# Layer 1 of a feature-interaction network: all four chunks in float32r passes through one product bank in PSUM

## What was changed

All four chunks of layer 1 are split into a high and a low part; no plain chunk remains. Products 0 to 2 of a tile go to a new PSUM bank, `z_bank`, and product 3 to `x_bank`; the bank is found by leaving the a groups two banks instead of three. Product 0 is made two tiles ahead. The squares of four tiles are made at once from a DMA-loaded tile and are copied into the stack by DMA. The sum of layer 2 and the folds, which DVE read from SBUF alone, are first copied by ACT into `z_bank` (for the sum with its relu). At the start ten and five warming matmuls are added. The tower's weights are loaded and split some tiles earlier, and the tower uses four banks in turn.

```diff
-BANKS = 3
+A_BANKS, D_BANKS = 2, 3
-SPLIT = (0, 3)
-PLAIN = (1, 2)
 Z0_AT, HI0_AT, LO0_AT = 13, 15, 15
-Z_AT, HI3_AT, LO3_AT, SQUARE_AT, STACK_AT = (0, 2, 3), 5, 5, (7, 8), 8
-L1_AT = {6: 0, 7: 1, 8: 2, 9: 3, 10: 4}
-P_AT, P_LO_AT, SUM1_AT, BASE_AT, SUM2_AT = 11, 11, 12, 13, 9
-FOLD1_AT, FOLD2_AT = (6, 7), (10, 14)
-TURN_TILE, TURN_AT = TPB - 3, (2, 11)
-KEEP_AT = (1, 2, 4, 10)
+Z_AT, HI_AT, LO_AT = (0, 3, 6), (2, 5, 8), (2, 5, 8)
+L1_AT = {4: (0,), 6: (1,), 9: (2,), 11: (3, 4)}
+P_AT, P_LO_AT, SUM1_AT, BASE_AT, SUM2_AT = 12, 12, 1, 13, 11
+FOUR = 4
+SQUARES_TILE, SQUARES_AT, FIRST_SQUARES_AT = FOUR - 2, 7, 3
+FOLD_AT, FOLD2_TILE, FOLD1_TILE = (7, 9), 1, 3
+TURN_TILE, TURN_AT, TURN_OUT_AT = TPB - 3, (8, 11), (10, 12)
+KEEP_AT = (1, 4, 9, 10)
+WARM_MATMULS = 10
...
+        def product_place(t, k):
+            if t == 0:
+                return spread_bank[0][k]
+            if t == 1:
+                return xb[:, 1, k + 1, :]
+            return x_bank[:, :] if k == CHUNKS - 1 else z_bank[:, :]
...  ACT
             def high_part(t, k):
-                place = spread_bank[k] if t == 0 else l1_bank[:, :] if k == 0 else x_bank[:, :]
-                nc.scalar.activation(z_hi[:, SPLIT.index(k), :], place, ACT.Copy).then_inc(z_hi_ready, 1)
-            def square(t, step):
...
+                nc.scalar.activation(z_hi[:, k, :], product_place(t, k), ACT.Copy).then_inc(z_hi_ready, 1)
+            def square_four(n, t):
+                act.wait_ge(four_in, 16 * (n + 1))
...
+                nc.scalar.activation(z_bank[:, :], x_four[:, :], ACT.Square).then_inc(four_squared, 1)
...
+                nc.scalar.activation(sq_hi[:, :], x_four[:, :], ACT.Square).then_inc(four_squared, 1)
+            def relu_layer2(t):
+                act.wait_ge(pool_summed, pool_steps(t, POOL_OPS))
+                act.wait_ge(z_lo_ready, CHUNKS * (t + 3) - 1 if t + 2 < T else CHUNKS * T)
...
+                nc.scalar.activation(z_bank[:, :], a_part[:, t % 2, :, :].rearrange(flat), ACT.Relu).then_inc(relued, 1)
...  DVE
             def products(t, k):
...
-                if k in PLAIN:
-                    wait(dve, l1_done, t)
-                    to = z[:, PLAIN.index(k), :]
...
+                    if k == CHUNKS - 1:
+                        dve.wait_ge(z_ready, CHUNKS * t + k)
+                    else:
+                        dve.wait_ge(z_lo_ready, CHUNKS * t + k if k else CHUNKS * (t - 1) + CHUNKS - 1)
+                        if k == 0:
+                            wait(dve, combined, t - 2)
...
+                nc.vector.tensor_tensor(product_place(t, k), one, other, ALU.mult).then_inc(z_ready, 1)
             def sum_layer2(t):
-                dve.wait_ge(pool_summed, pool_steps(t, POOL_OPS))
-                new = a_part[:, t % 2, :, :].rearrange(flat)
+                if t + 1 < T:
+                    dve.wait_ge(relued, t + 1)
+                    new = z_bank[:, :]
...  TensorE
-                if k in PLAIN:
-                    pe.wait_ge(z_ready, CHUNKS * t + k + 1)
-                    i = PLAIN.index(k)
-                    nc.tensor.matmul(l1_bank[:, :], w0[:, i, :], z[:, i, :], start=first, stop=False)
-                elif k in SPLIT:
...
+                if k < CHUNKS:
+                    pe.wait_ge(z_lo_ready, CHUNKS * t + k + 1)
+                    nc.tensor.matmul(l1_bank[:, :], w0h[:, k, :], z_hi[:, k, :], start=k == 0, stop=False)
+                    nc.tensor.matmul(l1_bank[:, :], w0l[:, k, :], z_hi[:, k, :], start=False, stop=False)
+                    nc.tensor.matmul(l1_bank[:, :], w0h[:, k, :], z_lo[:, k, :], start=False, stop=False)
...
-                    wait(pe, a_scaled, n + 1 - BANKS)
+                    wait(pe, a_scaled, n + 1 - A_BANKS)
...
-                    wait(pe, d_added, n + 1 - BANKS)
+                    wait(pe, d_added, n + 1 - D_BANKS)
```

More of the change, by code:

```diff
@@ L58 @@
 POOL_OPS = 3 * DG + 2
[L59 to L63, removed]
+SPLIT_HIGH_AT = {(T - 6, 14): (0,), (T - 5, 14): (1,), (T - 4, 14): (2,), (T - 3, 14): (3,), (T - 2, 14): (4, 5),
+                 (T - 2, 15): (6,), (T - 1, 0): (7,), (T - 1, 2): (8,), (T - 1, 3): (9,), (T - 1, 5): (10,),
+                 (T - 1, 7): (11,)}
+SPLIT_LOW_AT = {(T - 5, 4): (0,), (T - 4, 4): (1,), (T - 3, 4): (2,), (T - 2, 4): (3,), (T - 1, 1): (4,),
+                (T - 1, 6): (5,), (T - 1, 9): (6,)}
+SPLIT_LOW_NEEDS = (1, 2, 3, 4, 7, 11, 12)
+WEIGHTS_WITH = T - 5
+FEATURES2_AT, TURN_FEATURES_AT = 12, 4
 H1, H2, DENSE = 512, 256, 16
@@ L91, in build_cin_tower @@
         xb = sb("xb", [P, 2, CHUNKS + 1, C])
[L92 to L95, removed]
+        x_four = sb("x_four", [FOUR * F, C])
+        sq_hi = sb("sq_hi", [FOUR * F, C], F32R)
+        sq_lo = sb("sq_lo", [FOUR * F, C], F32R)
+        z_hi = sb("z_hi", [P, CHUNKS, C], F32R)
+        z_lo = sb("z_lo", [P, CHUNKS, C], F32R)
         z_stack = sb("z_stack", [3 * F, 2, C], F32R)
@@ L138, in build_cin_tower @@
         wt2_sb = e_ring[:, 0:TPB, :].rearrange(flat).rearrange("p (k n) -> p k n", n=H2)
+        feat1h, feat1l, feat2h, feat2l = (part[:, at:at + 2, :].rearrange(flat) for part in (z_hi, z_lo) for at in (0, 2))
         feat1_cols = feat1[:, :, :].rearrange(flat)
-        d_bank = [ctx.enter_context(nc.psum_tensor(f"d_bank{i}", [P, HG, N], F32)) for i in range(BANKS)]
-        a_bank = [ctx.enter_context(nc.psum_tensor(f"a_bank{i}", [P, HG, N], F32)) for i in range(BANKS)]
+        d_bank = [ctx.enter_context(nc.psum_tensor(f"d_bank{i}", [P, HG, N], F32)) for i in range(D_BANKS)]
+        a_bank = [ctx.enter_context(nc.psum_tensor(f"a_bank{i}", [P, HG, N], F32)) for i in range(A_BANKS)]
         l1_bank = ctx.enter_context(nc.psum_tensor("l1_bank", [P, C], F32))
         x_bank = ctx.enter_context(nc.psum_tensor("x_bank", [P, C], F32))
[L146 to L149, removed]
+        z_bank = ctx.enter_context(nc.psum_tensor("z_bank", [P, C], F32))
+        whole_banks = [*(bank_[:, :, :].rearrange(flat) for bank_ in (*d_bank, *a_bank)),
+                       l1_bank[:, :], x_bank[:, :], z_bank[:, :]]
+        first_turn = (z_bank[:, :], d_bank[FIRST_BANK][:, :, :].rearrange(flat))
+        early = [bank_[:, :, :].rearrange(flat) for bank_ in (a_bank[0], d_bank[0], a_bank[1], d_bank[1])]
+        spread_bank = (early, [*early[1:], x_bank[:, :]])
+        tower_bank = (early[2], z_bank[:, :], x_bank[:, :], early[0])
+        def product_place(t, k):
[4 more added lines that the diff above has]
+            return x_bank[:, :] if k == CHUNKS - 1 else z_bank[:, :]
         def rolled(t, c):
@@ L184, in build_cin_tower @@
         x_rows_out = sem("x_rows_out")
+        four_in = sem("four_in")
+        stacked = [sem("stacked0"), sem("stacked1")]
         loaded = [sem("loaded0"), sem("loaded1")]
@@ L208, in build_cin_tower @@
         stack_ready = sem("stack_ready")
+        four_squared = sem("four_squared")
+        four_split = sem("four_split")
+        relued = sem("relued")
         l1_done = sem("l1_done")
@@ L237, in group_no, with a_no, d_no @@
             return PAIRS * t + at
-        def bank_no(t, at):
-            return (group_no(t, at) + FIRST_BANK) % BANKS
+        def a_no(t, at):
+            return group_no(t, at) % A_BANKS
+        def d_no(t, at):
+            return (group_no(t, at) + FIRST_BANK) % D_BANKS
         def pool_steps(t, k):
@@ L246, in all_gathered, with folds_in, fold_no, turns_in @@
             return 16 * (F * (b // 2 + 1) - (0 if b % 2 else EARLY))
-        def turned_before(t):
-            n, at = divmod(t - 1, TPB)
-            return min(2 * BT, 2 * (n + 1) + (1 if at == TURN_TILE else 2 if at > TURN_TILE else 0)) if t else 2
+        def folds_in(t):
+            if t > TPB and t % TPB == FOLD2_TILE:
+                return t // TPB - 1, 2
+            if t > TPB and t % TPB == FOLD1_TILE:
+                return t // TPB - 1, 1
+            return None
+        def fold_no(b, layer, step):
+            return 4 * b + (0 if layer == 2 else 2) + step + 1
+        def turns_in(t):
+            return t % TPB == TURN_TILE and t // TPB + 1 < BT
+        def squares_in(t):
+            if t == 0:
+                return 0
+            return (t + 2) // FOUR if t % FOUR == SQUARES_TILE and t + 2 < T else None
         def kept(t):
@@ L290, in load @@
                 par = t % 2
-                sp.wait_ge(stack_ready, t - 1)
+                sp.wait_ge(z_lo_ready, CHUNKS * (t - 1))
+                if t == 2:
+                    sp.wait_ge(squared, 2)
                 sp.wait_ge(x_rows_out, 128 * (t // TPB + 1))
@@ L295, in load, with load_four, stack, load_weights @@
                     sp.dma_start(xb[:, par, k + 1, :], rolls(4 * k + 1, 4, 1, t)).then_inc(loaded[par], 16)
-            write_x_rows(0)
-            for t in range(2, T):
+            def load_four(n):
+                wait(sp, four_squared, 2 * n)
+                sp.wait_ge(x_rows_out, 128 * (FOUR * n // TPB + 1))
+                cols = x_rows[0:F, bass.ds(FOUR * n * C, C)]
```

(249 more changed lines are left out.)

96 lines of the change are left out of this document (38 added, 58 removed).

## The computation

```python
e = jnp.stack([tbl_f[ids[:, f]] for f in range(32)], axis=1)      # (1024, 32 fields, 32 dims), 32 tables
# two interaction layers, filters (1, 32*32, 128) and (1, 32*128, 128)
prev, outs = e, []
for W in (filter_0, filter_1):
    z = jnp.einsum('bhd,bmd->bhmd', e, prev).reshape(b, h * m, d)
    prev = jax.nn.relu(jnp.einsum('bpd,pn->bnd', z, W[0]))
    outs.append(prev)
z = jnp.sum(jnp.concatenate(outs, axis=1), axis=-1)               # (1024, 256)
h = jnp.concatenate([z, dense_ctx], axis=1)
h = jnp.maximum(h @ W_top1 + b_top1, 0.0)
h = jnp.maximum(h @ W_top2 + b_top2, 0.0)
y = h @ W_top3
```

## Baseline

| | before |
|---|---|
| time, median of 3 runs | 1720.63 us (1719.99 to 1722.26) |
| the profiled execution: time, span | 1721.52 us, 1719.5 us |
| TensorE clock granted | 1.00 |
| PE busy in the span | 1663.9 us (97%) |
| DVE busy | 1546.8 us (90%) |
| ACT busy | 1407.3 us (82%) |
| POOL busy | 1496.5 us (87%) |
| PE busy between 120 and 1680 us (1560 us) | 1555.83 us |
| PE busy between 0 and 60 us | 14.72 us |
| PE share of the chain that ended last | 95% |

### Profiler output for the unedited kernel

How to read it: one execution, slowest core, us unless ns; L and a number is a source line. 1 busy time by engine, 2 the same in 40 slices (tenths; PEclk the granted TensorE clock), 3 DMA queues, 4 the chain that set the end, 5 groups by cost and what they waited for, 6 DMA issues and landing times.

```text
span 1719.5 us, 28370 instructions
## 1 busy us (share of the span) xinstructions
PE 1663.9 (97%) x7072; PEld 1315.5 (77%) x7072; DVE 1546.8 (90%) x4820; ACT 1407.3 (82%) x4605; POOL 1496.5 (87%) x1158
## 2 busy tenths in 40 slices
PE   0999999999999999999999999999999999999998
PEld 0777877877877877787777787787787778778775
DVE  2799989999999999999999999999999999999894
ACT  4788888888878888888888888888888888888894
POOL 7799998999989989999989999999998997787782
PEclk9999999999999999999999999999999999999999
DMA  3311221212211121111221122121211112111100
GB/s 76 80 48 58 55 74 53 65 49 67 65 51 48 65 74 48 60 62 37 83 65 47 52 61 74 47 64 58 64 60 58 49 55 80 45 49 62 58 1 1
DMA packets 66945, 97.52 MB, mean 57 GB/s; under 512 B 8602, under 2 KB 25530, under 8 KB 66779
## 3 DMA queue, kind: packets, MB, share of 16 engines
q1 hardware_dynamic: 58586, 91.49, 15.3%
q0 software_dynamic: 8192, 4.21, 2.9%
HBM read 89.38 MB, written 6.30 MB: 56 GB/s over the span
## 4 chain that ended last, share of the span: by engine, by line
PE 95%; POOL 2%; ACT 2%; issue 1%; DVE 0%; DMA 0%; DVEq 0%; ACTq 0%
PE d_bank L827 14%; PE a_bank L827 13%; PE a_bank L828 13%; PE a_bank L829 13%; PE d_bank L829 13%; PE d_bank L828 13%; PE l_bank L809 6%; POOL landing L333 2%; PE l_bank L813 2%; PE l_bank L814 2%; PE l_bank L815 2%; PE l_bank L818 1%; ACT scaled L432 1%; PE a_bank L921 1%; PE a_bank L910 0%
## 5 line engine op out<-in xcount | busy, mean ns | idle before, releaser
L432 ACT ACTIVATE scaled<-a_bank,e_ring 128x128 f32<-128x128 f32 x4096 | 1168.5, 380 | 242.2 <-PE a_bank L829 235.2
L691 DVE SCALAR_TENSOR_TENSOR mixed<-d_bank,e_ring,scaled 128x128 f32<-128x128 f32 x4096 | 1128.6, 346 | 108.8 <-ACT scaled L432 106.0
L337 POOL TENSOR_TENSOR pair<-mixed 128x512 f32<-128x512 f32 x512 | 660.3, 1304 | 121.6 <-DVE mixed L691 106.8
L827 PE MATMUL a_bank<-w1h,p_hi 128*128 128x512 f32 x1024 | 452.2, 442 | 0.0
L827 PE MATMUL d_bank<-w1h,p_hi 128*128 128x512 f32 x1024 | 402.3, 393 | 4.2 <-DVE mixed L691 4.2
L828 PE MATMUL a_bank<-w1l,p_hi 128*128 128x512 f32 x1024 | 399.8, 390 | 0.0
L829 PE MATMUL a_bank<-w1h,p_lo 128*128 128x512 f32 x1024 | 399.7, 390 | 0.0
L829 PE MATMUL d_bank<-w1h,p_lo 128*128 128x512 f32 x1024 | 399.2, 390 | 0.0
L828 PE MATMUL d_bank<-w1l,p_hi 128*128 128x512 f32 x1024 | 398.9, 390 | 0.0
L337 POOL TENSOR_TENSOR a_sum<-pair 128x512 f32<-128x512 f32 x256 | 343.3, 1341 | 20.1
L333 POOL DMA_INDIRECT landing<-in_tbl,ids_all x256 | 254.4, 994 | 46.8 <-issue 14.9
(11 more groups left out here) (135 smaller groups left out, 1092.7 us busy)
## 6 DMA issues: line engine op xcount, KB each, us to landing
xb<-x_rows SPq DMA_DIRECT2D x310, 256.0 KB
landing<-in_tbl,ids_all POOLq DMA_INDIRECT x256, 3.1
x_rows<-x_t SPq DMA_DIRECT2D x32, 128.0 KB
x_rows<-x_t SPq DMA_DIRECT2D x32, 64.0 KB
landing<-in_wt SPq DMA_DIRECT2D x1, 512.0 KB, 6.4
e_ring<-in_wt SPq DMA_DIRECT2D x1, 512.0 KB, 11.3
mixed<-in_w_pairs SPq DMA_DIRECT2D x1, 256.0 KB, 3.3
mixed<-in_w_swapped SPq DMA_DIRECT2D x1, 256.0 KB, 2.9
```

Source lines behind the costliest of these rows:

```text
L337: nc.gpsimd.tensor_tensor(out_, in0, in1, ALU.add).then_inc(pool_summed, 1)
L432: last = nc.scalar.activation(scaled[:, at % (2 * HALF), h * N:(h + 1) * N], a_bank[bank_no(t, at)][:, h, :], ACT.Copy, scale=e_ring[:, t ...
L691: last = nc.vector.scalar_tensor_tensor(out=mixed[:, slot, cols], in0=d_bank[bank_no(t, at)][:, h, :], scalar=e_ring[:, t % (2 * TPB), fie ...
L827: nc.tensor.matmul(o, p_hi[:, par, cols], hi, start=True, stop=False)
```

## Timing with the edit

Run time went up by 2.9%.

| | before | after |
|---|---|---|
| time, median | 1720.31 us (1718.77 to 1722.26, 4 runs) | 1770.92 us (1767.40 to 1771.66, 4 runs) |
| ratio after / before, 95% interval | | 1.0293 (1.0280 to 1.0307) |
| span of the profiled execution | 1719.5 us | 1769.8 us |
| mean TensorE clock granted | 1.000 | 0.981 |
| PE busy, 120 to 1680 us | 1555.83 us | 1499.22 us |

The change made the kernel 2.9% slower, about 50 us. Not because TensorE has more to do: its busy time fell from 1663.9 to 1658.2 us. It stands idle for about 61 us of the 1560 us in the middle, where it stood idle for 4 us before.

A forecast was written before the change was run, and what follows sets the result against it. TensorE was taken to bound the steady part, busy 1555.83 of 1560 us. From 1720.6 us, 24.5 us of shorter layer 1 and 2 us at the end came off and 4 us of stalls were added: 1698 us, range 1686 to 1711.

The forecast's parts named there:

- what the three passes save: Layer 1 on TensorE: two plain chunks per tile become split ones, saving 0.38 us per tile, 24 to 25 us over 64.
- the forecast sum: Whole kernel: 24.5 us saved in the stream and 2 us at the end, less 4 us of stalls, giving 1698 us.
- DVE and ACT have room: Per tile, DVE's net +0.2 us fits in 1.65 us of idle, ACT's 0.9 us in 3.8 us.
- The ends: Last tile: 2 us counted back of about 4 us of gaps released by DVE; the start was called even.
- 3 to 5 us of stalls for two a banks: Two a banks leave ACT some 0.8 us of lag; its bunched operations stall TensorE 3 to 5 us in all.
- The forecast's slower case: ACT and DVE wait on each other through one product bank; TensorE stalls 0.55 us per tile, about 1730 us; slower 0.08.
- What is added lies on the other engines: Steady tiles: added work falls on DVE (net about +0.2 us per tile) and ACT (about 0.9 us), not TensorE.

## Review

### Why the prediction was wrong

**The main cause of the slowdown is one late DMA load in seven places.** The changed kernel makes the squares of four tiles from one tile, `x_four`, that SP (the engine whose queue issues the loads) fetches from DRAM. At each boundary between batches of eight tiles SP issues that load behind five others of 256 KB. It lands about 9 us after ACT needs it, ACT waits 65.5 us in the seven places together, and TensorE loses 60.8 us to that and about 16 us more to a halved clock. With that load issued ahead of the five, and nothing else changed, the kernel took 1692.74 us, 1.43% less than the kernel before on the same chip (1717.64 us); as changed it is 2.93% slower. The difference, 4.36% of 1720 us or 75 us, is the price of the order of two issues.

**What was right: what the three passes save.** The forecast was 0.38 us per tile for two plain float32 chunks turned into three float32r passes each, 24 to 25 us in all. The stack's matmul ends layer 1 once per tile; from one to the next it is 25.15 us before, and 24.74 us with the squares' load moved ahead. The timeline of PE, two tiles in a row, first of the kernel before, then of the one with the load moved ahead:

```profile
862.27 0.40 PE L818 MATMUL l_bank<-z_stack,w_stack 96*128 96x512 f32 x1
...
887.42 0.40 PE L818 MATMUL l_bank<-z_stack,w_stack 96*128 96x512 f32 x1
```

```profile
850.89 0.40 PE L944 MATMUL l_bank<-z_stack,w_stack 96*128 96x512 f32 x1
...
875.63 0.40 PE L944 MATMUL l_bank<-z_stack,w_stack 96*128 96x512 f32 x1
```

That is 0.41 us per tile, 26 us over 64 tiles. With the stall removed the kernel gained 24.9 us in all; the forecast sum, 22.5 us, was of the right size for that kernel.

**What was right: DVE and ACT have room.** Added work of about 0.2 us (DVE) and 0.9 us (ACT) per tile was said to fit. With the stall removed PE waits 0.2 us for ACT in 1400 us. Both additions were sized too large: in these 1400 us DVE was busy 1307.6 us before and 1330.6 us with the stall removed, ACT 1176.3 and 1215.9 us, while 55.1 and 56.2 tiles went by. Per tile that is 23.7 us of DVE both times, and about 0.3 us more of ACT. The sum of layer 2 was estimated at 0.69 us when read from PSUM, and took 0.681 us against 1.203 us from SBUF.

**The ends.** The forecast counted 2 us back at the last tile and called the start even. With the stall removed PE's waits for DVE at a d bank fall from 4.2 to 0.6 us. From the last group into an a bank to the end, though, the kernel takes 39.8 us where it took 37.4 before, so the tower gave much of that back; why is not shown. At the start PE now waits 2.5 us for a DMA copy of squares into the stack, which the forecast did not have either.

**What was too dear: 3 to 5 us of stalls for two a banks.** The forecast's slower case, about 1730 us, also had ACT and DVE hold TensorE up at the two a banks in every tile. The kernel before with only the third a bank taken away took 1719.03 us against 1717.64 us. A slower kernel came, but by another way: the wait that the profile shows, PE for ACT at an a bank, looks just like the one feared, and only the wait ahead of it (ACT for the DMA) tells the two apart.

**The step that failed: what was added was counted on the engines alone.** The forecast said "What is added lies on the other engines" and priced DVE's and ACT's operations. The change also adds DMA traffic with a date: `x_four`, 16 loads of 256 KB, and the squares' copies into the stack. None of it had a term. SP's list in the kernel, with one date from the trace, would have raised the question. SP can't load a new batch before its rows are written, at the first boundary of the changed kernel at 214.51; ACT's list has the squares after step 7 of the same tile, there at 224.80, so 10.3 us are left. Six loads took 233.73 - 214.51 = 19.2 us, 3.2 us each on average. By that estimate some three fit, and the squares' load is in time in about third place, which no run shows; in sixth place it was 9 us late. With the load put in fourth place, four loads took 13.9 us, TensorE waited 3.3 us per boundary on average, and the kernel took 1727.52 us. In the middle of a batch the rows are there early, 20.9 us were left, and the same sixth place held nothing up: it takes the late start and the order together.

The Trainium skill, in "DMA: Bandwidth & Descriptors", section "Queues, rings and completion order", says that on each DMA engine the descriptors of one queue are consumed in ring order. The runs agree as far as they go: with two loads fewer ahead, ACT waited 5.4 us less per boundary (part of it because the load was also issued earlier), and with none ahead not at all.

**A cost of its own: the clock.** In the changed kernel the granted clock was 0.50 (1.2 GHz) after the first of the seven idle stretches, ten passes came 0.43 us apart and not 0.23 us, and that is 2 us on top of 8.3 us of waiting. At all seven together the slow passes cost 16.5 us. With the 60.8 us that makes 77 us; the kernel as changed and the one with the load moved ahead differ by 75 us when each is set against the kernel before, and by 79.3 us in their profiled executions (1769.8 and 1690.5 us). The Trainium skill describes the like in "TensorE: Matmul & The Clock Gate", section "HAM oscillation — how this bites in real kernels": a wait for a DMA lets the clock drop, and the work behind it starts at half rate.

### What to carry to other kernels

A new DMA with a consumer in an engine's fixed list needs a term of its own: when its source is ready at the earliest, how many bytes stand ahead of it in its queue, and when the consumer comes to it. Issue first what is needed first, not what was there first. A wait of the bottleneck engine for its neighbour names only the last link, so look at what that neighbour waited for before blaming buffers.

### What was not expected of the hardware

A halved clock is no fixed price of an idle stretch. In the kernel with the squares' load put in fourth place of six, PE's first boundary wait was 2.83 us, and its next 3.35 us. The windows behind them (PE, PEld, DVE, ACT, POOL busy us; granted clock; DMA share; GB/s), first of the one, then of the other:

```profile
228.00:233.50 5.50, 5.50 (x13) 4.34 (x14) 3.88 (x13) 4.87 (x16) 2.67 (x3) 0.50 0.33 100
...
433.60:438.00 4.40, 4.35 (x18) 3.40 (x19) 3.88 (x13) 4.40 (x15) 2.10 (x2) 1.00 0.41 108
```

After the shorter wait the clock was 0.50 throughout the window, after the longer it was 1.00. Of the seven waits in that kernel, four were followed by passes at half rate (2.83, 4.72, 4.32 and 2.69 us) and three were not (3.35, 2.54 and 2.63 us). What decides between the two was not settled by these runs.
